# Row scatter in runs, expert units that wait for a computed part of it, a new split of the layer norm, and the last sums moved into the last batch

**Trace summary.** How to read it: one execution, slowest core, us unless ns; L and a number is a source line. 1 busy time by engine, 2 the same in 40 slices (tenths; PEclk the granted TensorE clock), 3 DMA queues, 4 the chain that set the end, 5 groups by cost and what they waited for, 6 DMA issues and landing times.

```text
span 297.7 us, 6723 instructions
## 1 busy us (share of the span) xinstructions
PE 271.2 (91%) x2029; PEld 253.7 (85%) x2029; DVE 220.7 (74%) x536; ACT 152.1 (51%) x347; POOL 227.8 (77%) x357
## 2 busy tenths in 40 slices
PE   8998798999999999999999999999999799899910
PEld 8898696898888889999998999999999698799810
DVE  4977999978898888999856777777785564861176
ACT  2875534544434555555537777777765453551000
POOL 5999836888888888888504888888888888887150
PEclk9999999999999999999999999999999999955555
DMA  6968900111111111511132555454545551111795
GB/s 221 344 238 297 303 9 20 51 46 48 50 50 52 51 53 51 157 41 52 51 111 80 152 145 152 136 157 145 160 121 154 160 154 44 46 35 44 239 395 211
DMA packets 33326, 37.38 MB, mean 126 GB/s; under 512 B 5534, under 2 KB 26142, under 8 KB 33294
## 3 DMA queue, kind: packets, MB, share of 16 engines
q1 hardware_dynamic: 27390, 25.89, 28.1%
q0 software_dynamic: 4320, 9.38, 8.9%
q10 hardware_dynamic: 1584, 1.73, 1.6%
HBM read 19.61 MB, written 17.37 MB: 124 GB/s over the span
## 4 chain that ended last, share of the span: by engine, by line
PE 69%; DVE 18%; issue 4%; DMA 4%; SPq 2%; ACT 1%; ACTq 0%; DVEq 0%
PE bank L762 9%; PE bank L944 9%; PE bank L787 8%; PE bank L932 5%; PE bank L933 4%; PE bank L934 4%; PE bank L777 4%; DVE acc L366 3%; PE bank L722 3%; PE bank L724 3%; PE bank L723 3%; PE bank L679 3%; DVE neg_max L1216 3%; PE bank L804 3%; DVE z_sb L1223 3%
## 5 line engine op out<-in xcount | busy, mean ns | idle before, releaser
L649 POOL DMA_INDIRECT rows_y<-xn,row_i x71 | 76.4, 1076 | 25.5 <-ACT xn L1121 14.4
L631 POOL DMA_INDIRECT slots_x<-xn,slot_i x64 | 63.4, 990 | 11.7 <-issue 10.2
L1020 ACT ACTIVATE feat<-z_sb 128x512 f32<-128x512 f32 x64 | 40.0, 632 | 61.7 <-DVE z_sb L1223 61.7
L1216 DVE TENSOR_REDUCE neg_max<-bank 128x16 f32<-128x512 f32 x60 | 39.9, 683 | 10.5 <-PE bank L724 10.4
L1223 DVE TENSOR_TENSOR z_sb<-bank,neg_max 128x512 f32<-128x512 f32 x60 | 39.8, 683 | 0.5
L944 PE MATMUL bank<-w_down,feat 128*128 128x128 f32 x284 | 38.6, 276 | 0.1
L762 PEld LDWEIGHTS bank<-v_aug,feat 128*128 128x128 f32 x256 | 32.5, 205 | 6.2 <-issue 4.7
L1121 ACT ACTIVATE xn<-bank,x_tile 128x128 f32<-128x128 f32 x71 | 23.0, 364 | 26.7 <-PE bank L944 26.6
L762 PE MATMUL bank<-v_aug,feat 128*128 128x36 f32 x256 | 33.2, 289 | 2.5 <-DVE att L1246 2.4
L944 PEld LDWEIGHTS bank<-w_down,feat 128*128 128x128 f32 x284 | 35.2, 192 | 0.3 <-issue 0.3
L932 PE MATMUL bank<-xT_high,w_high 128*128 128x256 f32 x112 | 34.1, 304 | 1.1 <-issue 0.6
(11 more groups left out here) (200 smaller groups left out, 577.7 us busy)
## 6 DMA issues: line engine op xcount, KB each, us to landing
slots_x<-w_down SPq DMA_DIRECT2D x40, 144.0 KB, 2.2
w_down<-w_expert_dram SPq DMA_DIRECT2D x43, 128.0 KB, 2.2
x_tile<-slots_x SPq DMA_DIRECT2D x28, 144.0 KB, 2.5
acc<-x_dram SPq DMA_DIRECT2D x8, 256.0 KB, 5.6
w_up<-w_expert_dram SPq DMA_DIRECT2D x8, 256.0 KB, 4.3
xn<-rows_y SPq DMA_DIRECT2D x8, 256.0 KB, 5.9
w_up<-rows_y SPq DMA_DIRECT2D x8, 256.0 KB, 5.9
out_dram<-acc ACTq DMA_DIRECT2D x5, 256.0 KB, 2.0
```

The source lines that it names most:

```text
L631: pool.indirect_dma_start(slots_x, bass.IndirectOffsetOnAxis(slot_i[k][:, i:i + 1], 0), xn[:, j, :], None).then_inc(scattered[n % FLIGHT], 16)
L649: pool.indirect_dma_start(rows_y, bass.IndirectOffsetOnAxis(row_i[:, n:n + 1], 0), y_tile(k, t), None)\
L1020: act.activation(feat[par][n][:, :], z_sb[n][:, :], ACT.Exp).then_inc(feat_ready, 1)
L1216: dve.tensor_reduce(neg_max[n][:, :], args(n, f), AX_X, ALU.max, negate=True).then_inc(z_negmax, 1)
```

**Starting point.**

| What | Value |
|---|---|
| time, median of 3 runs | 299.01 us (298.61 to 300.56) |
| the profiled execution's own time | 299.47 us |
| its span in the trace | 297.7 us |
| granted TensorE clock, mean of the span | 0.937 |
| busy: TensorE, VectorE, ScalarE, GpSimd | 271.2, 220.7, 152.1, 227.8 us |
| chain that ended last: TensorE, VectorE | 69%, 18% of the span |
| scatters (GpSimd), 64 | 63.4 us busy, 990 ns each |
| returns of expert rows (GpSimd), 71 | 76.4 us busy, 1,076 ns each |

**Task.**

```python
x = L0_attn_x                                   # (16, 256, 128)
xn = _layernorm(x, axis=-1)
x = x + attention(xn, w_qkv, w_out, b_out, proj) + experts(xn, router_w, router_b, temperature, wg, wp, wo)

# attention: 16 heads of 8 columns, 32 features each
z = einsum('bhtd,hdf->bhtf', q or k, proj); q', k' = exp(z - max(z))
kv = einsum('bhtf,bhtd->bhfd', k', v); k_sum = sum_t k'
out = einsum('bhtf,bhfd,bht->bhtd', q', kv, 1 / (q' @ k_sum + 1e-6)) @ w_out + b_out

# experts: 8 experts, 2 per token, gates by three rounds of a Sinkhorn normalisation
gates = sinkhorn((xn @ router_w.T + router_b) / max(temperature, 0.1))
vals, idx = top_k(gates, 2); weight = vals / (sum(vals) + 1e-8)
out = xn + sum_k weight_k * ((relu(xn @ wg[idx_k]) * (xn @ wp[idx_k])) @ wo[idx_k])
```

**Change tried.**

- The scatter goes in runs of 8 tiles (by the order in which routing numbers the tiles), the second choice of a run behind the first choice of the next.
- Each unit's table entry gets a third number: how many landings of scatters it needs, computed from where its last row comes from. Row loads of units 0 to 2 wait for this number, those from unit 3 on for all scatters.
- In each group of four tiles GpSimd normalises three and ScalarE one (before: two and two), and GpSimd's operation is a multiplication and an addition in place of a subtraction and a multiplication.
- The router's weights are widened from 8 to 128 columns; the dummy matrix products between the groups of transposes are left out after the first group.
- 12 batches of attention run ahead of the experts (before: 13).
- z of batch 15 is multiplied in the step of batch 14; the copies that kept it are gone.
- In the last batch VectorE adds two groups of planes ahead of the denominators and three ahead of the last projection's sum.

```diff
-    BY_ACT = 2
-    EARLY = 13
+    BY_ACT = 1
+    EARLY = 12
...
-        router_sb = sb("router_sb", [P, E])
+        router_sb = sb("router_sb", [P, P])
...
+        def tile_at(i):
+
+            return 2 * (i % NB) + i // NB
+
+        RUN = 8
+        RUNS = NT // RUN
+        SCATTER = []
+        for run in range(RUNS):
+            SCATTER.append((0, run))
+            if run >= 1:
+                SCATTER.append((1, run - 1))
+        SCATTER.append((1, RUNS - 1))
+
+        def landed_with(run):
+
+            return 16 * RUN * (SCATTER.index((1, run)) + 1) // FLIGHT
+
+        FIRST_LANDINGS, MORE_LANDINGS = landed_with(0), landed_with(1) - landed_with(0)
+        ALL_LANDINGS = landed_with(RUNS - 1)
+        WAIT_BY_UNIT = 3
...
-            read_unit(0)
-            for i in range(FLIGHT):
-                sp.wait_ge(scattered[i], 16 * NT * TOPK // FLIGHT)
             for k in range(LOOP):
-                if k > 0:
-                    read_unit(k)
+                read_unit(k)
+                if k < WAIT_BY_UNIT:
+                    needed = sp.value_load(unit_row[0:1, 3 * k + 2:3 * k + 3], min_val=FIRST_LANDINGS, max_val=ALL_LANDINGS)
+                    for i in range(FLIGHT):
+                        sp.wait_ge(scattered[i], needed)
+                if k == WAIT_BY_UNIT:
+                    for i in range(FLIGHT):
+                        sp.wait_ge(scattered[i], ALL_LANDINGS)
                 load_rows(*ahead(k, 0, 0))
...
             for g in range(NG):
-                pool.wait_ge(rstd_done, g + 1)
+                pool.wait_ge(shift_done, g + 1)
                 for t in range(GROUP - BY_ACT):
                     j = g * GROUP + t
-                    ins = pool.tensor_scalar(xn[:, j, 0:D], acc[:, j, :], moments[:, j, 0:1], rstd[:, j:j + 1],
-                                             ALU.subtract, ALU.mult)
+                    ins = pool.tensor_scalar(xn[:, j, 0:D], acc[:, j, :], rstd[:, j:j + 1], shift[:, j:j + 1],
+                                             ALU.mult, ALU.add)
                 ins.then_inc(xn_by_pool, 1)
...
-            for k in range(TOPK):
+            for m, (k, run) in enumerate(SCATTER):
                 pool.wait_ge(slots_ready, k + 1)
-                for j in range(NT):
-                    i = routing_tile(j)
-                    n = k * NT + j
-                    if k == 1 and j == 0:
-                        second_choice(0, SETTLED, 0)
-                    if k == 1 and j == SETTLED:
-                        second_choice(SETTLED, NT, 1)
+                if k == 1:
+                    second_choice(run)
+                for t in range(RUN):
+                    i = run * RUN + t
+                    n = m * RUN + t
                     if n >= FLIGHT:
                         pool.wait_ge(scattered[n % FLIGHT], 16 * (n // FLIGHT))
                     if n >= 1:
                         add_xn(n)
                     pool.indirect_dma_start(slots_x, bass.IndirectOffsetOnAxis(slot_i[k][:, i:i + 1], 0),
-                                            xn[:, j, :], None).then_inc(scattered[n % FLIGHT], 16)
+                                            xn[:, tile_at(i), :], None).then_inc(scattered[n % FLIGHT], 16)
...
             for g in range(NG):
-                keep_warm(2, 4)
+                if g < 1:
+                    keep_warm(2, 4)
                 transposes(g)
...
                 column_totals(2)
-                keep_z(0)
+                keep_warm(3, QT_BANK)
                 values(6)
                 values(7)
-                keep_z(1)
+                keep_warm(3, QT_BANK)
...
-                multiplied = front and not kept(f)
-                if multiplied:
+                if front:
                     z(0, f)
                     z(1, f)
...
                 if whole:
                     z(3, f)
-                    keep_z(2)
-                    keep_z(3)
...
+            def last_batch(b, par):
+
+                denominators(b - 1)
+                invert(b - 1)
+                divide(b - 1)
+                mask_kv(b, par)
+                add_projection(b - 1)
+                dve.wait_ge(bias_added, 2 * NT)
+                dve.wait_ge(acc_added, b)
+                for n in range(GROUPS_AHEAD):
+                    combine_group(n)
+                denominators(b)
+                invert(b)
+                divide(b)
+                for n in range(GROUPS_AHEAD, len(DVE_GROUPS) - 1):
+                    combine_group(n)
+                add_projection(b)
```

More of the change, by code:

```diff
@@ L62, in build_program @@
     NG = NT // GROUP
-    BY_ACT = 2
-    EARLY = 13
+    BY_ACT = 1
+    EARLY = 12
     FLIGHT = 4
-    SETTLED = 24
     YR = 16
     POOL_GROUPS = (1, 4)
+    GROUPS_AHEAD = 2
     UP = 3
@@ L76, in build_program @@
     slots_x = nc.dram_tensor("slots_x", [ROWS, DX], F32, kind="Internal").ap()
-    units = nc.dram_tensor("units", [UNITS, 2], I32, kind="Internal").ap()
+    units = nc.dram_tensor("units", [UNITS, 3], I32, kind="Internal").ap()
     rows_y = nc.dram_tensor("rows_y", [SLOT_TILES * ST + TOPK * TOKENS, D], F32, kind="Internal").ap()
@@ L147, in build_program @@
         top_sum, top_inv = sb("top_sum", [P, NT]), sb("top_inv", [P, NT])
-        second_weight = sb("second_weight", [P, NT])
         prefix, start = (sb(n, [P, E, NT]) for n in ("prefix", "start"))
@@ L160, in build_program @@
         unit_at, unit_shift, unit_expert = (sb(n, [P, 1]) for n in ("unit_at", "unit_shift", "unit_expert"))
-        unit_i = sb("unit_i", [P, 2], I32)
-        unit_row = sb("unit_row", [1, 2 * UNITS], I32)
+        unit_end, cells_before = sb("unit_end", [P, 1]), sb("cells_before", [P, 1])
+        last_cell_i, last_run_i = sb("last_cell_i", [P, 1], I32), sb("last_run_i", [P, 1], I32)
+        landings = sb("landings", [P, 1])
+        unit_i = sb("unit_i", [P, 3], I32)
+        unit_row = sb("unit_row", [1, 3 * UNITS], I32)
         w_up = sb("w_up", [P, E, 2 * FF])
@@ L192, in build_program @@
             sem(n) for n in ("zeros_set", "consts_set", "ident_set", "chunk_mask_set"))
-        head_set, proj_landed = sem("head_set"), sem("proj_landed")
+        head_set, proj_landed, router_filled = sem("head_set"), sem("proj_landed"), sem("router_filled")
         stats_done, moments_done, std_done, rstd_done, shift_done = (
@@ L304, in ahead @@
             return LOOP * q + r + n, q + (r + n) // LOOP, (r + n) % LOOP
[L306 to L312, removed]
         def kv_bank(b):
@@ L334, in y_tile, with tiles_of_run @@
         def y_tile(r, t):
-            return xn[:, 2 * (r % YR) + t, 0:D]
+            return xn[:, tile_at(2 * (r % YR) + t), 0:D]
+        def tile_at(i):
[13 more added lines that the diff above has]
+        WAIT_BY_UNIT = 3
+        def tiles_of_run(run, cols):
+            first = run % 2 * RUN
+            return xn[:, :, cols].rearrange("p (n two) c -> p two n c", two=2)[:, run // 2, first:first + RUN, :]
         def y_plane(k, g):
@@ L390, in read_expert @@
             if exists(k):
-                engine.reg_load([reg], unit_row[0:1, 2 * k + 1:2 * k + 2])
+                engine.reg_load([reg], unit_row[0:1, 3 * k + 1:3 * k + 2])
         def by_chunk(t, k):
@@ L433, in read_unit @@
             def read_unit(k):
-                sp.reg_load([rows_reg, expert_reg], unit_row[0:1, bass.ds(2 * k, 2)])
+                sp.reg_load([rows_reg, expert_reg], unit_row[0:1, bass.ds(3 * k, 2)])
             def load_rows(k, q, r):
@@ L459, in _ @@
             sp.wait_ge(zeros_landed, 16 * (ROWS // P // 2))
-            sp.wait_ge(experts_ready, 2)
+            sp.wait_ge(experts_ready, 3)
             sp.dma_start(units, unit_i[0:UNITS, :]).then_inc(units_staged, 16)
@@ L484, in _ @@
                         .then_inc(plane_landed[k][g], 16)
-            for n, g in enumerate(POOL_GROUPS):
-                store_group(sp, g, added_by_pool, n)
+            for n in range(GROUPS_AHEAD):
+                store_group(sp, DVE_GROUPS[n], added_by_dve, n)
+                store_group(sp, POOL_GROUPS[n], added_by_pool, n)
             sp.wait_ge(out_stored, 16 * (NG + 1))
@@ L492, in _, with row_after, second_choice @@
         def _(pool):
-            def row_after(k, first, end):
-                pool.iota(xn[:, first:end, D], pattern=[[1, end - first]], base=SPARE + k * TOKENS + first,
+            def row_after(k):
+                pool.iota(xn[:, :, D + 2 * k], pattern=[[1, NT]], base=SPARE + k * TOKENS,
                           channel_multiplier=NT, allow_small_or_imprecise_dtypes=True).then_inc(meta_set, 1)
-            def second_choice(first, end, part):
+            def second_choice(run):
                 for i in range(FLIGHT):
[L500 to L503, removed]
+                    pool.wait_ge(scattered[i], 16 * RUN * (SCATTER.index((0, run)) + 1) // FLIGHT)
+                pool.tensor_copy(tiles_of_run(run, slice(D, D + 2)), tiles_of_run(run, slice(D + 2, D + 4)))\
                     .then_inc(meta_set, 1)
```

(84 more changed lines are left out.)

7 lines of the change are left out of this document (removed).

**Predicted.** The prediction followed GpSimd's chain, with experts gaining only about 1 us; TensorE's late batches ending near 281 us and a tail of about 12 us put the span near 292 and the time at 293.0 us, range 287.5 to 298.5.

**Outcome.** Faster: a run takes 1.5% less time than it did.

The changed kernel took 295.47 us, median of 17 runs (293.10 to 298.76). In runs on the same chip the kernel before took 299.40 us. The ratio is 0.9845 with an interval of 0.9816 to 0.9875: 1.55% faster. The profiled execution took 293.10 us with a span of 291.0 us and was the fastest of the 17, so time differences to its trace come out up to some 2 us too large. What follows therefore goes by stages of the traces, and by the ratios for the whole.

What follows compares the result with a forecast made beforehand.

Steps and rivals of the forecast that it cites:

- batch 15 done near 281 us: End of TensorE's late attention: three full batches from 249 us end near 273, batch 15 near 281 us.
- GpSimd's chain as the thing to follow: Layer norm through plane loads: GpSimd carries one chain, idling 12 us before the first return because units wait for all scatters.
- The layer norm ending 6 us later: GpSimd's early layer norm: 24 tiles for 16 at 784 ns each end some 6 us later, scatters about 4.5 us later.
- The expert phase 5.5 us earlier but for the layer norm: Experts' start: units 0 to 2 starting early and one moved batch bring about 5.5 us; with later scatters only about 1 us.
- The slow clock at the end: Late attention on TensorE: costs of the moved work shrink by the slow clock, batch 14 having run at a granted 0.54.
- The moved batch, priced at 8 us: Late attention: the batch moved behind the experts costs TensorE about 8 us at the end, less the slow clock.
- the z of batch 15, priced at 4.5 us: Late attention: multiplying z of batch 15 there costs TensorE about 4.5 us at the end, less the slow clock.
- A tail of 12 us in place of 17 us by moving sums ahead: From the last denominators to the end of additions: five group additions ahead of the last projection cut 17 to about 12 us.

**Why the prediction was right, and where it was wrong.**

The prediction gave 293.0 us with a range of 287.5 to 298.5 us; the kernel took 295.47 us, 1.55% less than before. The direction and the range held; several terms of the sum did not, and that 293.0 lies so near is in part luck. The prediction had batch 15 done near 281 us and some 11 us from there to the end of the span; in the fastest execution its products up to the denominators were done by 276.6 us, and 14.4 us followed.

**The main cause.** The expert rows go back a little earlier, and TensorE's end does not get later for it. GpSimd's chain (layer norm, 64 scatters, 71 returns, then the loads of the planes and the sums) and TensorE's late attention end close together. The change moves the returns forward by 3.7 to 5.6 us (first return 157.92 to 154.23 us, last one 273.16 to 267.59 us) by running one attention batch behind the experts. With 13 batches ahead of the experts again and everything else as changed, the ratio to the kernel before was 1.0026 (interval 0.9975 to 1.0078) in place of 0.9845: the whole gain was gone, VectorE waited 7.6 us for planes, and TensorE came to the addition of batch 14's projection within half a microsecond of the changed kernel's 276.14 us. At the end the moved batch costs TensorE some 7.9 us: the four late batches took 29.6 us, and the three of that run 21.8 us, both at a granted clock of 1.00. The full clock pays for it, as the old kernel took 29.4 us for three, with the clock at 0.54 and 0.50 in the last two. With z of batch 15 taken out of batch 14's step again, the clock fell to 0.63 and 0.50 and the same four batches took 37.0 us; the total, 0.9883 (0.9816 to 0.9950), could not be told from the changed kernel's, so what the clock is worth is shown for the stage alone. The gain needs the quicker layer norm as well: with GpSimd's old operation put back in the changed kernel the ratio was 1.0001 (0.9951 to 1.0051).

**GpSimd's chain as the thing to follow: right.** The prediction said that GpSimd idles 12 us between scatters and returns and that the change works there. The idle became 9.01 us. In each of the five traces whose first return came more than 2 us later than the changed kernel's, the last additions began later too, by 2.2 to 7.4 us.

**The layer norm ending 6 us later: wrong, and in sign.** The prediction priced 24 tiles at the old operation's 784 ns. Multiplication and addition took 451 ns, so the layer norm ended at 19.15 us where it had ended at 19.96 us, and the first scatter came 1.0 us earlier, not 4.5 us later. With subtraction and multiplication put back in the changed kernel a tile took 797 ns, the first scatter came 5.1 us later and the ratio was 1.0001 (0.9951 to 1.0051). The consequence that the prediction drew from a slow layer norm, a loss of some 4.5 us in all of the chain, is what this run measured; only the premise was false.

The Trainium skill, "GPSIMD Engine Reference", section 3.1 "Elementwise — side-by-side cycle accounting", describes GpSimd's elementwise work as a software loop whose time per element depends on what its body does. The 797 and 451 ns, for one shape and two operations each, differ by the form alone; no run here shows what in the loop the difference is.

**The expert phase 5.5 us earlier but for the layer norm: too much.** This is the step that failed. The first return came 3.7 us earlier, although the layer norm helped. Of the 7.85 us of the moved step, TensorE lost 4.1 us before the experts began: it started the twelfth batch at 139.36 us, before at 135.24 us, after new waits of 1.64 us near 46 us and 1.68 us near 105 us, behind which the clock was at half for some microseconds each time. The prediction had no such term. In the changed kernel the attention, and not the scatters, set the start of the experts, as TensorE took up the rows of unit 2 at 149.98 us without waiting. Filling both waits with dummy products kept the clock at 1.00 there and brought the first expert rows to 144.34 us in place of 147.14 us, but unit 2 then waited 3.26 us for rows that had to wait for the last scatter, and the first return came at 156.46 us. The kernel was not told from the changed one (0.9819, 0.9727 to 0.9911). The scatters of that execution came 1.0 to 1.7 us later, so how much of the 2.8 us they would have hidden stays open. The computed landing counts are worth 2.6 us at the start of the experts, as the run in which units 0 to 2 wait for all scatters shows, but on this data only units 0 and 1 were loaded early: the row loads wait for the last scatter from unit 2 on, and not from unit 3 on as the prediction had it.

**The slow clock at the end: right in direction, too cautious in size.** The prediction had three batches at full speed from 249 to 273 us and the last one, slower, until 281 us. It was 246.5 to 270.0 us, and batch 15 also ran at 1.00, to 276.6 us. The moved batch, priced at 8 us, took 7.9 us; the z of batch 15, priced at 4.5 us, took 3.0 us at the full clock (four sets of products between 262.18 and 267.88 us).

The Trainium skill, "TensorE: Matmul & The Clock Gate", section "Loop structure matters more than you think", says: "Whether your matmuls stay warm is determined by **your loop nest**". The late windows agree: with z of batch 15 in batch 14's step the granted clock was 1.00, without it 0.63. In all six traces with z there it read 1.00 from 244 to 272 us. For batch 15 itself that did not always hold: in the run in which units 0 to 2 wait for all scatters it read 0.59 from 272 to 282 us.

**A tail of 12 us in place of 17 us by moving sums ahead: the reason did not hold.** The prediction counted from the last denominators. By that count the tail went from 16.8 to 8.15 us, as two groups of sums now stand ahead of them. Counted from the addition of batch 14's projection to the end of the last additions, it went from 15.8 to 12.4 us. With all sums put back behind the last projection this stretch was 13.85 us, and the whole kernel was no slower (0.9813, 0.9721 to 0.9905). So the order gives about 1.4 us of the 3.4 us. Most of the rest is the wait for the last projection, 1.95 us at full clock in place of 4.30 us at half. VectorE has the same sums to do in either order.

**What stays open.** The changed kernel's own runs spread over 5.7 us, from 293.10 us at a mean granted clock of 0.968 to 298.76 us at 0.935. What lets the clock fall in one execution and not in the next was not tried. The same early code reached the first expert rows at 147.14 us in one trace and at 150.31 us in another, where the clock was at half from 50 to 60 us. Effects of 1 to 3 us are therefore seen in stages of single traces, not in the total times, and such a reading holds only where what the engine waited for is seen beside it. No run put back alone GpSimd's old share of the layer norm (two tiles of four), the narrow router weights with the dummy products between the transposes, or the scatter without runs.

**What to carry to other kernels.**

When two chains end together, as GpSimd's returns and TensorE's attention do here, price a change on both: moving work across a phase pays on one chain only if the other gets the time back, here by a clock that stayed at full speed at the end. Do not price an operation on GpSimd by its neighbour in the trace when the arithmetic changes; the same tile took 784 and 451 ns. A wait that opens where filler work was taken out costs its own length and, at times, a stretch at half clock behind it; before filling it, look at what comes next, here rows that were not there yet.

**What the runs showed of the hardware that was not expected.**

GpSimd's operation on a 128x128 float32 tile with two per-row operands took 784 to 797 ns as subtraction and multiplication and 448 to 455 ns as multiplication and addition.

TensorE's granted clock fell from 1.00 to 0.50, that is from 2.4 to 1.2 GHz, after waits of 1.64 and 0.71 us near 46 us and again after a single wait of 1.68 us at 104.7 us, with TensorE busy before and behind. With 7 dummy products in each of the two places it stayed at 1.00 there.

The length of the wait does not tell whether the clock falls. At the later place the clock fell to about 0.5 behind waits of 1.50, 1.54, 1.60 and 1.68 us in four traces and stayed at 1.00 behind 1.50 and 1.69 us in two others. A wait of 1.82 us near 34 us left it at 1.00 in the changed kernel and was followed by 0.50 in the run with the dummy products.
